# wq's group sums on VectorE and by accumulating transfers, squares between the attention steps, x units held back, LoRA's B on 128 rows

## The chip, the cores and the metric

One Trainium2 chip; the kernel runs on its 8 cores at once, each with its own 1024 tokens, without exchange between cores. The metric is the device time of the slowest core in microseconds (us). A core has five engines that run side by side and meet only at semaphores: TensorE (PE; PEld for its weight loads), VectorE (DVE), ScalarE (ACT), GpSimd (POOL) and SyncE (SP). SP and POOL also issue the transfers between HBM and on-chip memory.

## The reference

x is 4 x 2048 x 4096 in float32. Two layers follow each other, each added to its input:

```python
x = x + attn(layernorm(x), wq, wk, wv, wo)
x = x + ffn(layernorm(x), gate, kernel, bias, lora_A, lora_B, lora_A_shared, lora_B_shared)

# attn: 32 query heads in 4 groups over 8 key/value heads of 128
scores = einsum('bghqd,bhdk->bhqk', q, k) / sqrt(128)   # summed over the 4 groups g
values = softmax(scores) @ v;  return values @ wo        # values: b x s x 1024
# ffn: x @ kernel + bias + (x A_eff) B_eff + (x A_shared) B_shared
```

The einsum sums the queries of the four groups, so q is needed only as the sum of the four 128-column blocks of wq that belong to one key/value head.

## The kernel before

A core takes half of one sequence as its own 1024 tokens (512 per column block c) and needs keys and values of the other half as well.

**Front.** The 2048 tokens of x come in 8 units of 256 tokens, each in four transfers of 1 MB by SP (run_sync, L287): units 0 to 3 are the other half, 4 to 7 the own one. VectorE sums a unit (unit_sum), TensorE spreads the mean, VectorE subtracts it (unit_centre, L543) into xc, TensorE forms a gram for the variance. K, Q and V are jobs of 32 matmuls on centred x (kq, L907; vv, L921); 1/std is applied when a job is copied out of PSUM. Their weights come from GpSimd's queue as float32 and are stored as bf16 in five ring slots, in the order of SLICES (slice_in, two halves of 128x2048 each); a slice waits for the jobs that used its slot last. For each head's Q, the first group of wq lands in the ring and the other three in the two buffers qt (part_in); GpSimd adds them to the ring (q_add, L391, six adds per head) and counts p_qa, for which the Q job waits. GpSimd's queue is one list in program order: slices, parts, adds and the loads of wo for column sums (wo_sum_in).

**Steps.** 64 steps (8 heads x 8 query tiles) of attention. In step t TensorE makes the scores of t, then transposes P and multiplies it with V for t - 1; between these, at three places, stand quanta of the remaining K, Q and V jobs (FILL), in steps 57 to 64 items of the WO stage (WO_FILL). VectorE takes the maximum (L700), copies half of P transposed (L705), scales P_tm by 1/sum (L711). Behind the scale stand column sums of wo (WSUM_AT, L716) and products for LoRA's effective A and B (LORA_AT, L738), which wait for transfers. ScalarE makes the exp (L829), which releases the next scores.

**WO stage.** 66 items: for each c a mean item and 32 items of 8 matmuls (wo_item, L1025). VectorE adds x and subtracts the mean into xc2 (wo_work, L684, L688). ScalarE squares xc2 (square2, L813) and GpSimd adds the squares into accq2 (L503); add 33 (n == 32) waits for t_v2, which variance2(0) on TensorE raises after the first 32. Between later adds GpSimd issues A_cat and B_cat (n == 48) and the first slices of the FFN's matrix (ker_in at n = 52, 56, 60, and after the loop). TensorE runs variance2(0) after item ("w", 1, 3) and variance2(1) after the second ker block.

**FFN.** For 32 output blocks and two c: 32 matmuls (ker_main, L1110), one LoRA matmul over the 64 rows of B_cat and Ax (lora_b, L1113). VectorE scales and adds (L762, L767), SP stores.

Of the kernel before, what the change touches and what calls it, by code (L numbers as in the profile page):

```python
# [13 lines left out]
D = 4096  # L14
# [60 lines left out]
SLICES += [("v0", 0, 1), ("v1", 0, 1), ("k", 0, 1), ("q", 0, 1)]  # L75
# [15 lines left out]
ARRIVED = [SLOT[:n + 1].count(SLOT[n]) for n in range(len(SLICES))]  # L91
# [35 lines left out]
for _k in range(32):  # L127
    LORA_AT.setdefault(28 + _k * 28 // 32, []).append(_k)
WSUM_AT = {5 + w * 22 // 15: w for w in range(16)}


def build_nc():
# [67 lines left out]
    B_cat = sb("B_cat", [64, D], BF16, 36)  # L200
    A_cat = sb("A_cat", [128, 2048], BF16, 44)
    A3 = A_cat.rearrange("p (kc r) -> p kc r", r=64)
    Ax = sb("Ax", [64, 1024], BF16, 156)
# [38 lines left out]
    with contextlib.ExitStack() as stx:  # L242
# [26 lines left out]
        v_mc, v_m2, v_xn, v_c2, v_y = (mk(n) for n in ("v_mc", "v_m2", "v_xn", "v_c2", "v_y"))  # L269
# [4 lines left out]
        p_qa, p_q2 = mk("p_qa"), mk("p_q2")  # L274


        def run_sync(e):
            e.dma_start(out=idn[:, :], in_=ident).then_inc(d_id, 16)
            for u in range(8):
                for g in range(4):  # L280

                    if u == 3:
                        e.wait_ge(v_c, g + 1)
                    elif u > 3:
                        e.wait_ge(v_c, 4 * (u - 1) + g + 1)
                    sem = (d_xb if u == 1 else d_xb2 if u == 2 else d_x)[g]
# [19 lines left out]
            e.wait_ge(p_qa, 48)  # L306
# [48 lines left out]
        def run_gpsimd(e):  # L355
            n_q = [0]

# [9 lines left out]
            def part_in(i, a):  # L367

                if n_q[0] >= 2:
                    e.wait_ge(p_qa, n_q[0] - 1)  # L370
                n_q[0] += 1
                e.dma_start(out=qt_b[a % 2][:, :], in_=wq[i, 1 + a // 2][:, (a % 2) * 2048:(a % 2 + 1) * 2048]).then_inc(d_q[a % 2], 16)

            def q_begin(i):
                n = SL[("q", i, 1)]
                slice_in(n)
                if i == 0:
                    e.wait_ge(t_job, N_PH1)
                part_in(i, 0)
                part_in(i, 1)  # L380

            def q_add(i, a):
                n = SL[("q", i, 1)]
                hf = a % 2
                if a < 2:
                    e.wait_ge(d_w[SLOT[n]][hf], 16 * ARRIVED[n])
                e.wait_ge(d_q[hf], 16 * (3 * i + a // 2 + 1))
                if a >= 2:
                    e.wait_ge(p_qa, 6 * i + a - 1)
                dst = ring[SLOT[n]][:, hf * 2048:(hf + 1) * 2048]  # L390
                e.tensor_tensor(dst, dst, qt_b[hf][:, :], ALU.add).then_inc(p_qa, 1)  # L391
                if a < 4:
                    part_in(i, a + 2)
# [11 lines left out]
            e.wait_ge(d_x[3], 16)  # L405
            for n in range(1, 20):
# [5 lines left out]
            for a in range(6):  # L412
                q_add(0, a)
# [814 lines left out]
```

## Time and profile before

| | us |
|---|---|
| runs | 1618.41, 1586.87, 1591.18 |
| median | 1591.18 |
| profiled execution | 1593.38 |
| its span, slowest core (7) | 1591.2 |
| spans of the 8 cores | 1561.8 to 1591.2 |
| mean granted clock of TensorE, cores | 0.956 to 0.973 |
| busy: PE / DVE / ACT / POOL | 1426.5 / 793.9 / 290.0 / 411.7 |

The page of the profile is one execution on the slowest core. Busy times of the engines overlap; what a stage costs is seen in the waits of TensorE in that stage. A row of the timeline gives start, duration, engine, line, what is written from what, and in brackets how long the engine stood idle before it and who released it. POOL and SP rows with DMA_DIRECT2D are issues of transfers, not the transfers.

### The profile page before, as it was taken

What the parts mean: (1) busy time and instruction counts of PE and PEld (TensorE: products, weight loads), DVE (VectorE), ACT (ScalarE), POOL (GpSimd) and SP (SyncE); (2) the same over time, 40 slices, a digit from 0 to 9 for tenths busy, and PEclk for the clock granted to TensorE, in tenths of its full rate; (3) what the DMA queues carried; (4) which work ended last, traced back from release to release, by engine and by line L of the source; (5) the groups of instructions that cost most, each with busy time, mean ns of one, the idle gap of its engine ahead of it and who ended that gap; (6) DMA issues with size and microseconds to landing.
All of it is one profiled execution on the core that took longest, in us unless ns stands there. A gap on an engine that the chain in (4) does not pass through costs nothing.

```text
span 1591.2 us, 24700 instructions; the slowest of 8 cores (1561.8 to 1591.2 us)
## 1 busy us (share of the span) xinstructions
PE 1426.5 (90%) x9528; PEld 841.3 (53%) x9528; DVE 793.9 (50%) x792; ACT 290.0 (18%) x407; POOL 411.7 (26%) x334
## 2 busy tenths in 40 slices
PE   1689999996998889998779879769999999999998
PEld 1478579884575456656545435324444444444443
DVE  5465545235467587787777669647221211212122
ACT  0000001110243334433324424332000000000000
POOL 1000101035457267164650100878000000000000
PEclk9699999998998999999989989979999999999999
DMA  9915948691887987778662896918656656655521
GB/s 258 254 45 137 222 66 175 101 197 33 131 139 122 157 137 127 153 151 168 132 159 80 157 213 200 303 37 126 154 123 137 127 115 131 131 120 121 125 60 40
DMA packets 73662, 221.33 MB, mean 139 GB/s; under 512 B 15888, under 2 KB 15888, under 8 KB 67344
## 3 DMA queue, kind: packets, MB, share of 16 engines
q0 software_dynamic: 35264, 117.98, 44.5%
q1 hardware_dynamic: 38288, 101.78, 20.0%
q8 instruction: 81, 1.33, 0.3%
q14 instruction: 29, 0.24, 0.1%
HBM read 312.01 MB, written 25.69 MB: 212 GB/s over the span
## 4 chain that ended last, share of the span: by engine, by line
PE 65%; DMA 12%; DVE 8%; POOL 7%; issue 5%; ACT 2%; SPq 0%; DVEq 0%; POOLq 0%; ACTq 0%
PE psS L1110 19%; PE psF L1110 9%; PE psF L907 7%; PE psF L921 5%; PE psS L921 5%; PE psS L907 5%; DMA qt<-wq 5%; POOL ring L391 3%; POOL accq L503 3%; PE psF L1025 3%; DMA ring<-wk 2%; DVE stats L700 2%; ACT P_tm L829 2%; PE psS L1053 2%; PE psO L1081 2%
## 5 line engine op out<-in xcount | busy, mean ns | idle before, releaser
L907 PE MATMUL psF<-xc,ring 128*128 128x512 bf16 (+1 forms) x1184 | 270.5, 377 | 3.4 <-DVE xc L543 3.4
L391 POOL TENSOR_TENSOR ring<-ring,qt 128x2048 bf16<-128x2048 bf16 x48 | 203.8, 4247 | 120.8 <-DMA qt<-wq 120.3
L907 PEld LDWEIGHTS psF<-xc,ring 128*128 128x128 bf16 x1184 | 115.6, 101 | 117.1 <-issue 11.7
L762 DVE TENSOR_TENSOR psS<-psS,rB 128x512 f32<-128x512 f32 x44 | 30.8, 699 | 263.8 <-PE psS L1113 263.8
L1110 PE MATMUL psS<-xc,kbuf 128*128 128x512 bf16 x704 | 155.8, 379 | 2.6 <-DVE xt L684 2.6
L700 DVE TENSOR_REDUCE stats<-psS 128x1 f32<-128x2048 f32 x64 | 146.1, 2282 | 6.8 <-PE psS L1053 6.4
L921 PE MATMUL psF<-ring,xc 128*128 128x256 bf16 x1184 | 145.6, 281 | 0.0
L829 ACT ACTIVATE P_tm<-psS,stats 128x2048 bf16<-128x2048 f32 x64 | 125.8, 1965 | 79.8 <-DVE stats L700 77.7
L907 PE MATMUL psS<-xc,ring 128*128 128x256 bf16 (+1 forms) x672 | 107.2, 325 | 36.2 <-DMA ring<-wk 16.5
L492 POOL DMA_DIRECT2D kbuf<-ker x64 | 34.0, 534 | 377.9 <-PE psS L1113 238.3
L921 PEld LDWEIGHTS psF<-ring,xc 128*128 128x128 bf16 x1184 | 118.2, 101 | 20.7 <-issue 2.2
L1110 PEld LDWEIGHTS psS<-xc,kbuf 128*128 128x128 bf16 x704 | 67.2, 98 | 85.8 <-issue 8.0
L907 PEld LDWEIGHTS psS<-xc,ring 128*128 128x128 bf16 x672 | 70.4, 106 | 71.3 <-issue 44.2
L1110 PE MATMUL psS<-xc_1b,kbuf 128*128 128x512 bf16 x440 | 98.6, 379 | 0.0
L824 ACT ACTIVATE PT<-psT 128x1024 bf16<-128x1024 bf16 x64 | 65.5, 1024 | 173.6 <-PE psT L1064 173.6
L921 PE MATMUL psS<-ring,xc 128*128 128x256 bf16 x864 | 96.1, 273 | 0.0
L711 DVE TENSOR_SCALAR P_tm<-P_tm,stats 128x2048 bf16<-128x2048 bf16 x64 | 88.0, 1375 | 6.8
L503 POOL TENSOR_TENSOR accq<-accq,sq 128x512 f32<-128x512 f32 x62 | 87.7, 1415 | 11.6 <-ACT sq L813 3.7
L921 PEld LDWEIGHTS psS<-ring,xc 128*128 128x128 bf16 x864 | 84.4, 98 | 9.7
L543 DVE TENSOR_TENSOR xc<-stgA,acc 128x2048 bf16<-128x2048 f32 x24 | 64.9, 2766 | 24.5 <-PE psF L921 24.0
L762 DVE TENSOR_TENSOR psF<-psF,rB 128x512 f32<-128x512 f32 x20 | 14.0, 699 | 115.6 <-PE psF L1113 115.6
L1110 PE MATMUL psF<-xc,kbuf 128*128 128x512 bf16 x320 | 70.8, 379 | 0.0
(137 smaller groups left out, 1663.5 us busy)
## 6 DMA issues: line engine op xcount, KB each, us to landing
kbuf<-ker POOLq DMA_DIRECT2D x64, 512.0 KB, 8.0
stgA<-xln SPq DMA_DIRECT2D x24, 1024.0 KB, 13.4
qt<-wq POOLq DMA_DIRECT2D x48, 512.0 KB, 6.8
ring<-wk POOLq DMA_DIRECT2D x32, 512.0 KB, 15.3
ring<-wv POOLq DMA_DIRECT2D x32, 512.0 KB, 12.9
ring<-wq POOLq DMA_DIRECT2D x16, 512.0 KB, 12.9
wsb<-wo POOLq DMA_DIRECT2D x16, 512.0 KB, 9.0
lst<-lat SPq DMA_DIRECT2D x16, 512.0 KB, 6.4
```

The source lines that it names most:

```text
L391: e.tensor_tensor(dst, dst, qt_b[hf][:, :], ALU.add).then_inc(p_qa, 1)
L503: ins = e.tensor_tensor(accq2[:, :], accq2[:, :], sq2[n % 2][:, :], ALU.add)
L543: e.tensor_tensor(xc[:, LN_SLOT[u], g * 8:(g + 1) * 8, :], STG[u][g].rearrange("p (kc t) -> p kc t", t=256), acc[:, :].unsqueeze(1).to_bro ...
L700: e.tensor_reduce(nmx[:, t % 2:t % 2 + 1], psS[:, :], AX.X, ALU.max, negate=True).then_inc(v_mx, 1)
L711: e.tensor_scalar(P_tm[t % 2][:, :], P_tm[t % 2][:, :], r, None, ALU.mult).then_inc(v_p, 1)
L762: mine(e.tensor_tensor(src, src, rB[:, c * 512:(c + 1) * 512], ALU.mult))
L824: e.activation(PT[0][:, :], psTb[:, :], AF.Copy).then_inc(a_cp, 1)
L829: e.activation(P_tm[t % 2][:, :], psS[:, :], AF.Exp, bias=nmx[:, t % 2:t % 2 + 1], accum_out=sexp[:, t % 2:t % 2 + 1]).then_inc(a_e, 1)
L907: ins = e.matmul(dst, ring[w][:, kc * 128:(kc + 1) * 128], x, start=(kc == 0), stop=(kc == 31))
L921: ins = e.matmul(bank(BANK[n])[:, 0:256], xc[:, LN_SLOT[unit], kc, (t % 2) * 128:(t % 2 + 1) * 128], ring[SLOT[s]][:, (kc % 16) * 256:(kc ...
L1025: ins = e.matmul(dst, wo_sb[ft // 4][:, (ft % 4) * 1024 + kc * 128:(ft % 4) * 1024 + (kc + 1) * 128], O_fm[kc][:, c * 512:(c + 1) * 512], ...
L1110: e.matmul(bank(n % 6), kbuf[o % 5][:, kc * 128:(kc + 1) * 128], xc2(c, kc), start=(kc == 0), stop=False)
```

## The change

- SLICES takes head 0's q slice ahead of its v0, v1 and k slices. Its other three groups come as accumulating transfers into the ring (part_added), each half waiting for the one before it; the Q job of head 0 waits for the ring's own semaphore.
- For heads 1 to 7 the adds move from GpSimd to VectorE: 42 tensor_tensor in the steps that QADD_AT names (steps 0 to 49), behind the scale. part_in waits for v_qa. GpSimd's list is written anew without adds.
- WSUM_AT and LORA_AT begin later; LoRA's last product stands in step 56 and not in 55.
- SP issues x unit 1 only when the first half of slice 1 has landed and unit 2 when that of slice 3 has. GpSimd issues slices 0 and 1 at the third quarter of unit 0, 2 and 3 at that of unit 1, the rest at that of unit 2.
- square2 runs in steps 58 to 64, three WO items behind; sd2(0) comes after all squares. variance2(0) stands behind all WO items.
- B_cat and Ax get 128 rows, rows 64 to 127 set to zero by VectorE; lora_b uses all 128.

```diff
-SLICES += [("v0", 0, 1), ("v1", 0, 1), ("k", 0, 1), ("q", 0, 1)]
+SLICES += [("q", 0, 1), ("v0", 0, 1), ("v1", 0, 1), ("k", 0, 1)]
...
-    LORA_AT.setdefault(28 + _k * 28 // 32, []).append(_k)
-WSUM_AT = {5 + w * 22 // 15: w for w in range(16)}
+    LORA_AT.setdefault(30 + _k * 27 // 32, []).append(_k)
+WSUM_AT = {6 + w * 23 // 15: w for w in range(16)}
+QADD_AT = {}
+for _i, _ts in enumerate([(0, 1, 2, 3, 3, 4), (7, 8, 9, 10, 11, 12), (15, 16, 17, 18, 19, 20), (22, 23, 24, 25, 26, 27),
+                          (31, 32, 33, 34, 35, 36), (38, 39, 40, 41, 42, 43), (44, 45, 46, 47, 48, 49)]):
+    for _a, _t in enumerate(_ts):
+        QADD_AT.setdefault(_t, []).append((_i + 1, _a))
...
-    B_cat = sb("B_cat", [64, D], BF16, 36)
+    B_cat = sb("B_cat", [128, D], BF16, 36)
-    Ax = sb("Ax", [64, 1024], BF16, 156)
+    Ax = sb("Ax", [128, 1024], BF16, 156)
...
 # run_sync, before each x transfer
+                    if u in (1, 2) and g == 0:
+                        e.wait_ge(d_w[1 if u == 1 else 3][0], 16)
...
 # run_gpsimd
             def part_in(i, a):
-                if n_q[0] >= 2:
-                    e.wait_ge(p_qa, n_q[0] - 1)
-                n_q[0] += 1
+                k = 6 * (i - 1) + a
+                if k >= 2:
+                    e.wait_ge(v_qa, k - 1)
                 e.dma_start(out=qt_b[a % 2][:, :], in_=wq[i, 1 + a // 2][:, (a % 2) * 2048:(a % 2 + 1) * 2048]).then_inc(d_q[a % 2], 16)
...
-                e.tensor_tensor(dst, dst, qt_b[hf][:, :], ALU.add).then_inc(p_qa, 1)
...
+            def part_added(part):
+                n = SL[("q", 0, 1)]
+                for hf in (0, 1):
+                    e.wait_ge(d_w[SLOT[n]][hf], 16 * (ARRIVED[n] - 4 + part))
+                    e.dma_start(out=ring[SLOT[n]][:, hf * 2048:(hf + 1) * 2048], in_=wq[0, part][:, hf * 2048:(hf + 1) * 2048],
+                                accum_op=ALU.add).then_inc(d_w[SLOT[n]][hf], 16)
...
             e.wait_ge(d_x[2], 16)
             slice_in(0)
-            e.wait_ge(d_x[3], 16)
...
+            slice_in(1)
+            e.wait_ge(d_xb[2], 16)
+            slice_in(2)
+            slice_in(3)
+            e.wait_ge(d_xb2[2], 16)
+            for n in range(4, 17):
+                slice_in(n)
+            part_added(1)
+            slice_in(17)
+            slice_in(18)
+            part_added(2)
+            part_added(3)
+            slice_in(19)
+            slice_in(20)
+            slice_in(22)
+            slice_in(23)
+            part_in(1, 0)
+            part_in(1, 1)
+            slice_in(24)
+            wo_sum_in(0)
+            wo_sum_in(1)
+            slice_in(21)
+            part_in(1, 2)
...
 # run_vector, in step t, behind WSUM_AT and ahead of LORA_AT
+                for i, a in QADD_AT.get(t, []):
+                    n = SL[("q", i, 1)]
+                    k = 6 * (i - 1) + a
+                    if a < 2:
+                        e.wait_ge(d_w[SLOT[n]][a], 16 * ARRIVED[n])
+                    else:
+                        e.wait_ge(v_qa, k - 1)
+                    e.wait_ge(d_q[a % 2], 16 * (k // 2 + 1))
+                    dst = ring[SLOT[n]][:, (a % 2) * 2048:(a % 2 + 1) * 2048]
+                    e.tensor_tensor(dst, dst, qt_b[a % 2][:, :], ALU.add).then_inc(v_qa, 1)
...
+                if WO[w] == ("w", 1, 31):
+                    e.wait_ge(t_wo, 48)
+                    e.memset(B_cat[64:128, :], 0.0).then_inc(v_z, 1)
+                    e.memset(Ax[64:128, :], 0.0).then_inc(v_z, 1)
...
 # run_scalar, fills(t, place)
+                for w in WO_FILL.get((t, place), []):
+                    if w >= 3 and WO[w - 3][0] == "w":
+                        square2(32 * WO[w - 3][1] + WO[w - 3][2])
...
-            for w in range(len(WO)):
+            for w in range(N_WO_FILL - 3, len(WO)):
                 if WO[w][0] == "w":
                     square2(32 * WO[w][1] + WO[w][2])
-                if WO[w] == ("w", 1, 6):
-                    sd2(0)
+            sd2(0)
             sd2(1)
...
 # run_tensor
             for w in range(N_WO_FILL, len(WO)):
                 wo_item(w)
-                if WO[w] == ("w", 1, 3):
-                    variance2(0)
...
-                e.matmul(bank((2 * o + c) % 6), B_cat[0:64, o * 128:(o + 1) * 128], Ax[0:64, c * 512:(c + 1) * 512],
+                e.matmul(bank((2 * o + c) % 6), B_cat[:, o * 128:(o + 1) * 128], Ax[:, c * 512:(c + 1) * 512],
...
+            variance2(0)
             ker_main(0, 0)
```

## Rows read from the trace of the kernel before

**Rows 1.** Windows, steps: PE, PEld, DVE, ACT, POOL busy (instructions); clock, DMA share, GB/s

```profile
409.10:910.10 501.00, 448.86 (x3634) 289.81 (x3633) 362.07 (x300) 191.59 (x244) 224.96 (x134) 0.95 0.72 139
```

**Rows 2.** Waits of TensorE in the steps: us, times, longest

```profile
PE psO L1081 <- DVE PT L705: 23.0, 11, 5.9
PE psT L1064 <- DVE P_tm L711: 17.0, 11, 4.1
```

**Rows 3.** Timeline of GpSimd and VectorE in the steps

```profile
438.75 4.05 POOL L391 TENSOR_TENSOR ring<-ring,qt 128x2048 bf16<-128x2048 bf16 x1
439.35 4.00 DVE L711 TENSOR_SCALAR P_tm<-P_tm,stats 128x2048 bf16<-128x2048 bf16 x1
...
458.41 2.28 DVE L700 TENSOR_REDUCE stats<-psS 128x1 f32<-128x2048 f32 x1
...
466.24 2.28 DVE L700 TENSOR_REDUCE stats<-psS 128x1 f32<-128x2048 f32 x1
...
669.56 2.28 DVE L700 TENSOR_REDUCE stats<-psS 128x1 f32<-128x2048 f32 x1
...
674.42 0.75 DVE L711 TENSOR_SCALAR P_tm<-P_tm,stats 128x2048 bf16<-128x2048 bf16 x1
675.09 1.28 DVE L738 SCALAR_TENSOR_TENSOR lacc<-lst,stats,lacc 128x1024 f32<-128x1024 f32 x1
676.29 2.28 DVE L700 TENSOR_REDUCE stats<-psS 128x1 f32<-128x2048 f32 x1
...
869.29 2.28 DVE L700 TENSOR_REDUCE stats<-psS 128x1 f32<-128x2048 f32 x1
```

**Rows 4.** Groups by line on VectorE, in the steps

```profile
L711 DVE TENSOR_SCALAR P_tm<-P_tm,stats 128x2048 bf16<-128x2048 bf16 x55 | 81.2, 1477 | 5.9
```

**Rows 5.** Timeline of the first 60 us, GpSimd and TensorE

```profile
15.68 1.20 POOL L364 DMA_DIRECT2D ring<-wk  x2 [14.98 <-DMA stgA<-xln]
...
59.70 3.32 PE L907 MATMUL psS<-xc,ring 128*128 128x256 bf16 x16 [3.18 <-DMA ring<-wk]
```

**Rows 6.** Timeline of the own half's first jobs, 300 to 385

```profile
301.34 1.07 POOL L364 DMA_DIRECT2D ring<-wv  x2 [26.62 <-PE psS L921]
307.89 8.90 DVE L543 TENSOR_TENSOR xc<-stgA,acc 128x2048 bf16<-128x2048 f32 x4 [23.98 <-PE psF L921]
346.13 7.07 PE L907 MATMUL psF<-xc,ring 128*128 128x512 bf16 x32
355.62 20.46 DVE L543 TENSOR_TENSOR xc<-stgA,acc 128x2048 bf16<-128x2048 f32 x4 [0.17 <-DVE acc L535]
374.17 9.96 PE L907 MATMUL psS<-xc,ring 128*128 128x512 bf16 x32 [12.32 <-POOL ring L391]
```

**Rows 7.** Timeline of the WO stage's end, GpSimd and TensorE

```profile
999.18 47.17 POOL L503 TENSOR_TENSOR accq<-accq,sq 128x512 f32<-128x512 f32 x31
1046.63 2.04 PE L1092 MATMUL psT<-accq,onesf 128*128 128x512 f32 x2 [22.49 <-POOL accq L503]
1078.35 1.75 POOL L507 DMA_DIRECT2D A_cat<-last  x1
1101.56 7.07 PE L1110 MATMUL psS<-xc,kbuf 128*128 128x512 bf16 x32 [2.59 <-DVE xt L684]
```

**Rows 8.** Timeline of TensorE in the FFN

```profile
1205.47 0.39 PE L1113 MATMUL psF<-Ax,B_cat 64*128 64x512 bf16 x1
1205.79 7.08 PE L1110 MATMUL psS<-xc,kbuf 128*128 128x512 bf16 x32
```

**Rows 9.** DMA queues in the first 135 us: packets, MB, share

```profile
q1 hardware_dynamic: 2736, 16.84, 39.4%
q0 software_dynamic: 1440, 5.24, 22.5%
```

**Rows 10.** Landing of qt's transfers after their issue

```profile
DMA to landing us min/median/max: 5.3/6.8/24.3
```

**Rows 11.** Landing of ker's first slices, 1060 to 1140

```profile
DMA to landing us min/median/max: 6.1/8.1/11.9
```

## What the change will do: the prediction

> **What bounds the kernel now.** I read the clocks of the cores first (no die stands apart), then busy time by stage, TensorE's waits, and the timeline of each engine where TensorE waits. The attention steps are the largest stage: from the first scores at 409.1 to the last fill job at 910.1 TensorE is busy 448.9 of 501.0 us, VectorE 362.1 and GpSimd 225.0 [rows 1]. TensorE's named waits there are for VectorE: 23.0 us for PT copies, 17.0 for the scaled P_tm [rows 2]. The reason stands in the timeline: a GpSimd add of a wq group takes 4.05 us, and the P_tm scale that starts during it ends only with it, after 4.00 us; the same scale alone takes 0.75 [rows 3]. All 55 scales of the stage took 81.2 us, 1477 ns each [rows 4]; at 0.75 it would be 41.
>
> At the start TensorE waits for wk: the third K job's second half starts at 59.70, after a wk slice issued 44 us earlier queued among x units [rows 5]. At 361.9 TensorE waits 12.3 us for GpSimd's adds of head 0, and VectorE's centring of unit 7 takes 20.46 us beside those adds where unit 6 took 8.90 [rows 6]. At the end GpSimd's 31 adds of squares take 47.17 us after the steps; TensorE waits 22.5 us for them, and the first ker matmuls start at 1101.56 [rows 7]. From there TensorE is full, but each LoRA matmul over 64 rows occupies 0.32 us of its pitch, where a 128-row matmul of the same width takes 7.01/32 = 0.219 [rows 8].
>
> **The change part by part, in us.** The sum is made against the profiled execution's own 1593.4 (span 1591.2 and 2.2 around it); the median of the runs shown is 1591.2, so it stands for them.
>
> *x units held back.* In the first 135 us the DMA engines spent 39.4% on four x units and 22.5% on five wk slices [rows 9], so a unit costs 0.394*135/4 = 13.3 and a slice 6.1. Now slices 0 and 1 go alone behind unit 0: issued at 15.7 as before, they end near 30. Unit 1 goes at the first half of slice 1, about 28, and ends near 47; slices 2 and 3 are issued at its third quarter, 43.5, so slice 2 ends near 53.5. The third K job then ends at 55.6 instead of 63.0, and the mean of unit 1, queued behind it on TensorE, moves with it. Behind that point the chain of centring, K jobs and gram has no DMA wait, so the shift stays: -7.4. Unit 2 goes at slice 3's first half, about 57, and ends at 75; VectorE wants its last quarters only at 80, so the held-back unit is covered by 5 us; SP's unit 3, queued behind, has 20. Without the cover the part is worth 0; it can't be worth more than about 11.
>
> *wq of head 0.* It moves ahead in SLICES, and three accumulating transfers per half replace six adds. Gone are the 12.3 us, and 3 us by which the Q job behind the wait ran longer (9.96 against 7.07 of a K job) [rows 6]; centring unit 7 beside no add takes 8.9 and ends before its V job wants it. Less small reordering: -14.6. What is late next is K's slice, now issued behind the third part on GpSimd's queue. The K job ran at 346.1 and would be due at about 348. Slices 17 and 18 are issued at 301.3 as v slices were [rows 6], then part 2, while x unit 7 loads. No trace row has an accumulating transfer. At the price of a plain half (6.1/2 = 3.05) part 2 lands at about 330 and K's first half at 343: no wait. At twice that the K slice is 12 late. I take half as much again, 4.6: some 3 late. Part: -11.6, ends -14.6 and -2.6. The Trainium skill, "DMA: Bandwidth & Descriptors", Rules for kernel authors, says that an accumulate reads its destination and writes it later. By that rule a bf16 half is read besides its fp32 source, which points above the plain price; by it alone the sum would move by some 3 us. No row here shows it.
>
> *wq of heads 1 to 7.* 42 adds go to VectorE, one behind the scale in each of 42 places of steps 0 to 49. Not shown in the trace is a bf16 add from two SBUF tiles of 128x2048. Bounds: 0.75 (the scale, one bf16 tile of this size) and 2.2 (centring, 8.90/4, two inputs, as many elements). I take 1.25, nearest to lacc's 1.28 with two inputs and as many bytes [rows 3]. The Trainium skill, "VectorE: DVE Perf Modes", Side-by-side, gives about 1.22 for a two-input bf16 pass over 2048. By it the sum would be 1 us less.
> VectorE's chain of a step, start of one maximum to the next, is 4.86 to the scale, 0.67 for it, then what stands behind: 1.20 for a LoRA product, 6.73 in all [rows 3]. With an add 1.25 more: 8.0. A step with a wo sum takes 7.83 (458.41 to 466.24), so the sum takes 2.3 or less, with an add 9.1; over steps 6 to 29 (16 sums, 18 adds) the mean is 8.0. TensorE's own step is these 7.83. So the two are about even, and VectorE's single long steps fall into TensorE's 1.7 us of slack between an exp and the next scores. Steps 0 to 39: 40*7.83 = 313, and 5 where the slack runs out. In 40 to 47 TensorE has one job less, so VectorE sets 8.0: 65 with a doubled product. 48 and 49: 16. Together 399. DMA waits: 5 at the first steps, where 63 us of slices and parts queue within 60 us; 8 for lst at the first and 17th product; 5 elsewhere: 417. Before, steps 0 to 49 took 409.1 to 869.3 = 460 [rows 1, 3]. Part: -43. I checked the GpSimd queue's order by steps: each part is issued two steps (16 us) before its add, and landed in 6.8 at the median [rows 10]. The waits moved onto VectorE queue the next maximum, hence exp, hence scores behind them. The later LoRA places move the last product to step 56; x loads of the WO stage go one step later, but before they came only when the last wo loads (issued at 910) were through, so 0, at most +8.
>
> *Squares between the steps.* ACT's squares and GpSimd's adds now begin in step 58; 32 adds are done before c=0 ends, and the 22.5 wait goes. In the steps, three adds of 1.5 each can hold VectorE's scale: 0 to 12, I take +4. But variance2(0) now stands behind all WO items on TensorE, and GpSimd's 33rd add still waits for it, and the first ker loads stand on GpSimd's queue behind 20 more adds. So: WO resumes at 1046.6 - 22.5 = 1024.1; 28 items of 8 matmuls at 0.219 end at 1073.2, variance 1.0: 1074.2. Then one copy 0.8, 20 adds at 47.17/31 = 1.52 make 30.4, A_cat and B_cat issues 2.3 [rows 7], first half landing 6.1 [rows 11]: 1113.8. TensorE has idled 40 us, and as behind the 12.3 us wait [rows 6] the first 32 matmuls take some 3 longer. Against 1101.56: +15 by these rows, +12 if adds go at 1.4 with VectorE idle; I take +14. VectorE's two memsets and ACT's square root lie in that idle time: 0.
>
> *LoRA's B on 128 rows.* 62 matmuls behind 1124 at 0.32 - 0.219: -6.3; ends 0 (if the 0.1 isn't the row count) and -6.3. The rows added are zeros; nothing loads them.
>
> Sum: -7.4 - 11.6 - 43 + 4 + 14 - 6.3 = -50.3, so 1543.
>
> **Rivals.**
> 1. The accumulating transfers cost twice a plain one or more: K's slice and the Q job come 12 or more late. For it: no row prices them; against: 45 us lie between the issue at 301 and the K job at 346. 1593.4 - 50.3 + 9 = 1552, with threefold price 1565.
> 2. VectorE becomes the bound: the add runs at 2.2. 42*0.95 = 40 more on a chain that is even with TensorE, of which slack takes a quarter: 1573. For it: centring's row; against: lacc's, with the bytes of this add.
> 3. The end doesn't wait: no 40 us idle, WO runs into ker. Then -25 instead of +14: 1504. Against it: the waits named above, all in the code.
> 4. Slower than before: VectorE waits for each part. Two buffers and one add per step leave a transfer 16 - 0.6 - 1.25 = 14 us; each us above costs one per pair, 21 pairs. It eats the gain from a landing of 14 + 50/21 = 16.4 and is 2% slower (1625) from 18. For it: the longest landing was 24.3; against: the median 6.8 [rows 10], DMA share 0.72 [rows 1].
> 5. Holding x back does nothing, since unit 1 comes as much later as slice 2 comes earlier: 1550.
>
> **Chances.** Forecast (1530 to 1558) 0.58; rival 1 0.12; rival 2 0.12; rival 3 0.05; rival 4 0.07; rival 5 0.06. Range 1518 to 1572: it leaves out most of 3, 4 and half of 2. A measurement tells about 2% here: faster by over 2% is below 1559.4. Forecast 0.56 of 0.58, rival 1 0.06, 3 0.05, 5 0.05: 0.72; same 0.23; slower 0.05.
>
> **What would show it.** The third K job's end near 56; Q of head 0 without a wait and the first scores near 390; the scale's mean near 0.8 and adds near 1.25; steps of about 8; no wait at variance2(0) but 35 to 40 us in front of the first ker matmul, released by ker's transfer, with GpSimd's second run of adds in it; LoRA's matmuls at 0.22. A wait for qt on VectorE beyond 20 us in sum, or a wait for k in front of head 0, would make it wrong.

## The result, and the profile after

| | us |
|---|---|
| runs of the changed kernel | 1565.53, 1567.99, 1599.95, 1660.69 |
| profiled execution, and its span (core 5) | 1565.5, 1563.9 |
| spans of the 8 cores | 1544.3 to 1563.9 |
| ratio to the kernel before | 0.9865, 95% interval 0.9825 to 0.9905 |

The ratio compares undisturbed runs only; in the two longest runs one die ran at a lower clock, and they lift the median to 1583.97. The change is a gain of 1.35%, less than the 2% that decides here, so it counts as the same, though the interval leaves out 1. By the profiled executions it is 1593.38 - 1565.53 = 27.85 us, where 50.3 were predicted.

The windows of both kernels, cut at the first scores, the maxima of steps 50, 56 and 63 and the first ker matmul (columns as in [rows 1]), show where. Before:

```profile
409.10:869.30 460.20, 410.70 (x3331) 267.76 (x3330) 333.91 (x272) 173.99 (x223) 222.80 (x130) 0.95 0.72 138
869.30:918.80 49.50, 42.01 (x348) 24.59 (x345) 34.84 (x45) 20.85 (x25) 4.28 (x8) 1.00 0.79 159
918.80:983.60 64.80, 56.00 (x386) 30.84 (x387) 48.26 (x64) 21.84 (x27) 0.00 (x0) 0.92 0.79 210
983.60:1101.60 118.00, 92.65 (x459) 43.00 (x457) 79.91 (x101) 45.26 (x70) 89.31 (x67) 0.90 0.60 157
1101.60:1591.20 489.60, 484.09 (x2178) 208.22 (x2178) 99.89 (x131) 3.02 (x5) 35.57 (x64) 1.00 0.53 117
```

After:

```profile
392.10:831.90 439.80, 402.34 (x3332) 264.36 (x3330) 316.02 (x311) 174.36 (x223) 46.30 (x86) 0.97 0.76 142
831.90:884.60 52.70, 42.73 (x333) 24.76 (x330) 33.68 (x36) 20.53 (x25) 4.33 (x8) 0.94 0.71 155
884.60:958.20 73.60, 59.66 (x406) 32.37 (x407) 55.13 (x75) 30.19 (x43) 19.86 (x15) 0.88 0.74 191
958.20:1085.10 126.90, 88.99 (x455) 41.90 (x453) 78.07 (x103) 30.82 (x49) 59.09 (x47) 0.87 0.50 136
1085.10:1563.90 478.80, 473.24 (x2178) 214.19 (x2178) 99.28 (x130) 7.70 (x12) 42.48 (x70) 1.00 0.56 122
```

| stage | before | after | difference | predicted |
|---|---|---|---|---|
| to the first scores | 409.1 | 392.1 | -17.0 | -19.0 |
| steps 0 to 49 | 460.2 | 439.8 | -20.4 | -43 |
| steps 50 to 55 | 49.5 | 52.7 | +3.2 | 0 |
| steps 56 to 62 | 64.8 | 73.6 | +8.8 | +4 |
| last step and WO's end, to ker | 118.0 | 126.9 | +8.9 | +14, with 3 of ker's first block |
| FFN | 489.6 | 478.8 | -10.8 | -6.3 |
| sum | 1591.2 | 1563.9 | -27.3 | -50.3 |

The stall of P_tm behind GpSimd's adds [rows 2, 3] is gone. The groups of VectorE in steps 0 to 49 answer to [rows 4]: the scale takes 753 ns instead of 1477, and an add 1217:

```profile
L748 DVE TENSOR_TENSOR ring<-ring,qt 128x2048 bf16<-128x2048 bf16 x42 | 51.1, 1217 | 17.2 <-DMA qt<-wq 17.2
L723 DVE TENSOR_SCALAR P_tm<-P_tm,stats 128x2048 bf16<-128x2048 bf16 x50 | 37.7, 753 | 6.0 <-DVE stats L721 0.9
```

What took its place stands in the waits of the same stretch (total, times, longest). TensorE's wait for P_tm of [rows 2] no longer appears, and its wait for PT fell from 23.0 to 15.2. VectorE now waits for transfers (qt takes the parts of wq, lst the inputs of LoRA's products):

```profile
PE psO L1114 <- DVE PT L717: 15.2, 6, 6.1
PE psF L953 <- DMA ring<-wv: 7.1, 2, 5.6
...
DVE ring L748 <- DMA qt<-wq: 17.2, 3, 9.9
...
DVE lacc L757 <- DMA lst<-lbt: 6.5, 1, 6.5
DVE lacc L760 <- DMA lst<-lat: 4.7, 4, 2.1
...
DVE lacc L757 <- DMA lst<-lat: 2.9, 1, 2.9
```

VectorE's four lines sum to 31.3 us (17.2 + 6.5 + 4.7 + 2.9). TensorE's 7.1 for wv lie in step 2, beside VectorE's longest wait, and are not added. Rows of the changed kernel's timelines in order of time; the text below goes through them:

```profile
52.99 6.36 PE L939 MATMUL psS<-xc,ring 128*128 128x256 bf16 x32 [11.45 <-DMA ring<-wk]
...
300.40 1.86 POOL L388 DMA_DIRECT2D ring<-wq  x2
327.66 0.86 POOL L388 DMA_DIRECT2D ring<-wq  x1 [25.41 <-DMA ring<-wq]
...
402.07 0.53 POOL L381 DMA_DIRECT2D qt<-wq  x1 [7.89 <-DVE ring L748]
...
424.52 1.22 DVE L748 TENSOR_TENSOR ring<-ring,qt 128x2048 bf16<-128x2048 bf16 x1 [9.89 <-DMA qt<-wq]
...
861.88 1.28 DVE L760 SCALAR_TENSOR_TENSOR lacc<-lst,stats,lacc 128x1024 f32<-128x1024 f32 x1 [7.88 <-DMA lst<-lbt]
...
909.81 0.69 DVE L696 TENSOR_TENSOR xt<-xt,psF 128x512 f32<-128x512 f32 x1 [8.38 <-DMA xt<-xres]
...
928.84 4.62 POOL L515 TENSOR_TENSOR accq<-accq,sq 128x512 f32<-128x512 f32 x3 [4.00 <-ACT sq L843]
929.47 1.18 DVE L723 TENSOR_SCALAR P_tm<-P_tm,stats 128x2048 bf16<-128x2048 bf16 x1
931.36 0.98 DVE L700 TENSOR_TENSOR xc<-xt,mB 128x512 bf16<-128x512 f32 x1
...
1049.34 22.36 POOL L515 TENSOR_TENSOR accq<-accq,sq 128x512 f32<-128x512 f32 x16
1079.36 1.11 POOL L504 DMA_DIRECT2D kbuf<-ker  x2
1085.08 9.05 PE L1141 MATMUL psS<-xc,kbuf 128*128 128x512 bf16 x32 [37.09 <-DMA kbuf<-ker]
...
1132.34 7.07 PE L1141 MATMUL psF<-xc,kbuf 128*128 128x512 bf16 x32
1139.24 0.38 PE L1144 MATMUL psF<-Ax,B_cat 128*128 128x512 bf16 x1
1139.46 2.75 PE L1141 MATMUL psF<-xc_1a,kbuf 128*128 128x512 bf16 x12
```

The third K job ends at 59.35. Part 2 of head 1 is issued at 402.07 and its add begins at 424.52, 22.5 us later, with a wait of 9.89. In the steps in which the WO stage begins the scale takes 1.18 and the subtract 0.98 beside GpSimd's adds of squares, where both kernels show 0.75 and 0.69 without them. At the end TensorE waits 37.09 us for ker, whose first transfer stands on GpSimd's queue behind 20 adds (16 of them in the row of 22.36). A LoRA matmul holds its slot on TensorE for 0.22 us, from its start to that of the next matmul.

### The profile page after: what moved, and what is told of

It reads as the page before. It is cut to its first block, busy times and chain, and to the rows that moved or that the text cites. A ratio compares the mean times of both kernels' runs of the same rounds, so it can differ in the third digit from the quotient of the medians.

```text
span 1563.9 us, 24688 instructions; the slowest of 8 cores (1544.3 to 1563.9 us)
## 1 busy us (share of the span) xinstructions
PE 1402.5 (90%) x9528; PEld 841.6 (54%) x9528; DVE 767.7 (49%) x836; ACT 288.4 (18%) x407; POOL 205.4 (13%) x286
## 4 chain that ended last, share of the span: by engine, by line
PE 66%; DMA 13%; DVE 9%; issue 5%; ACT 3%; POOL 2%; DVEq 0%; SPq 0%; ACTq 0%; POOLq 0%
PE psS L1141 20%; PE psF L1141 9%; PE psF L939 8%; PE psF L953 6%; PE psS L939 5%; PE psS L953 4%; DVE stats L712 3%; PE psS L1058 3%; ACT P_tm L863 3%; PE psF L1058 2%; PE psS L1086 2%; DMA ring<-wq 2%; DMA ring<-wk 2%; DMA ring<-wv 2%; DMA lst<-lbt 2%
## 5 line engine op out<-in xcount | busy, mean ns | idle before, releaser
L939 PE MATMUL psF<-xc,ring 128*128 128x512 bf16 (+1 forms) x1184 | 266.6, 373 | 4.0 <-DVE xc L555 3.1
L939 PEld LDWEIGHTS psF<-xc,ring 128*128 128x128 bf16 x1184 | 114.2, 100 | 116.3 <-issue 11.7
L953 PE MATMUL psF<-ring,xc 128*128 128x256 bf16 x1184 | 140.9, 275 | 7.1 <-DMA ring<-wv 7.1
L515 POOL TENSOR_TENSOR accq<-accq,sq 128x512 f32<-128x512 f32 x62 | 83.9, 1353 | 35.7 <-ACT sq L843 28.6
L1141 PEld LDWEIGHTS psS<-xc_1b,kbuf 128*128 128x128 bf16 x440 | 43.1, 98 | 51.9
L1114 PE MATMUL psO<-PT,V_oth 128*128 128x128 bf16 x512 | 41.0, 226 | 32.7 <-DVE PT L717 32.4
L1058 PE MATMUL psF<-O_fm,wo_sb 128*128 128x512 bf16 x296 | 69.0, 380 | 0.2
## 6 DMA issues: line engine op xcount, KB each, us to landing
stgA<-xln SPq DMA_DIRECT2D x24, 1024.0 KB, 15.1
ring<-wq POOLq DMA_DIRECT2D x22, 512.0 KB, 10.9
```

Source lines behind the costliest of these rows:

```text
L515: ins = e.tensor_tensor(accq2[:, :], accq2[:, :], sq2[n % 2][:, :], ALU.add)
L939: ins = e.matmul(dst, ring[w][:, kc * 128:(kc + 1) * 128], x, start=(kc == 0), stop=(kc == 31))
L953: ins = e.matmul(bank(BANK[n])[:, 0:256], xc[:, LN_SLOT[unit], kc, (t % 2) * 128:(t % 2 + 1) * 128], ring[SLOT[s]][:, (kc % 16) * 256:(kc ...
L1058: ins = e.matmul(dst, wo_sb[ft // 4][:, (ft % 4) * 1024 + kc * 128:(ft % 4) * 1024 + (kc + 1) * 128], O_fm[kc][:, c * 512:(c + 1) * 512], ...
L1114: ins = e.matmul(psO[:, 0:128], V_blk(blk, h * 128, (h + 1) * 128), PT[blk // 8][:, (blk % 8) * 128:(blk % 8 + 1) * 128], start=(blk == 0) ...
L1141: e.matmul(bank(n % 6), kbuf[o % 5][:, kc * 128:(kc + 1) * 128], xc2(c, kc), start=(kc == 0), stop=False)
```

## The experiments

The second table says what each run edits. e3, e4, e8 and e11 leave out part of the sums, so what they return is not the reference's result; they only price a piece. Comparisons of steps go by the start of one maximum on VectorE to the next, as a mean over the 8 cores, since single cores differ: steps 0 to 49 take 436 to 459 us on the cores of the kernel before and 426 to 438 on those of the changed one. The windows and waits that are shown below are of the slowest core of each run; where a gain is read from them, the mean of the cores stands beside it.

| step | before | after | e5 | e3 | e2 | e9 | e12 |
|---|---|---|---|---|---|---|---|
| 2 | 8.03 | 16.57 | 7.85 | 16.58 | 16.40 | 7.85 | |
| 3 | 8.50 | 10.82 | 8.47 | 8.61 | 11.00 | 8.47 | |
| 12 | 8.22 | 12.47 | 8.86 | 8.86 | 12.49 | 8.86 | |
| 30 | 7.07 | 10.91 | 11.41 | 7.76 | 11.26 | 11.32 | |
| 43 | 9.28 | 12.71 | 13.15 | 11.12 | 12.79 | 13.69 | 18.07 |
| 52 | 6.74 | 12.55 | 12.41 | 13.15 | 12.64 | 12.52 | 12.80 |
| 56 | 6.60 | 9.29 | 9.29 | 9.29 | 9.29 | 9.29 | 6.61 |
| 57 | 19.20 | 21.78 | 21.55 | 21.74 | 21.49 | 21.19 | 18.63 |
| 60 | 7.91 | 8.63 | 8.63 | 8.63 | 7.91 | 8.63 | 8.63 |

| run | edit | profiled, us | ratio to before, 95% interval |
|---|---|---|---|
| the change | all edits | 1565.5 | 0.9865 (0.9825 to 0.9905) |
| e1_variance_back | changed kernel, variance2(0) back at its old place | 1529.4 | 0.9627 (0.9566 to 0.9688) |
| e2_squares_old | changed kernel, the whole edit on squares undone | 1550.4 | 0.9735 (0.9676 to 0.9794) |
| e3_parts_small | changed kernel, parts of wq with an eighth of their bytes | 1553.0 | 0.976 (0.972 to 0.980) |
| e4_adds_small | changed kernel, adds over 64 of 2048 columns | 1549.3 | 0.9746 (0.9699 to 0.9793) |
| e5_order | changed kernel, another order of GpSimd's list | 1552.7 | 0.977 (0.9725 to 0.9815) |
| e6_rows128 | kernel before, LoRA's B on 128 rows | 1570.0 | 0.9926 (0.9898 to 0.9954) |
| e7_x_held | kernel before, x units held back | 1580.9 | 0.9947 (0.9927 to 0.9967) |
| e8_plain0 | changed kernel, head 0's transfers plain | 1570.1 | one run, no ratio |
| e9_back_order | changed kernel, e1 and e5 together | 1518.4 | 0.9536 (0.946 to 0.9612) |
| e10_head0 | kernel before, head 0 by accumulating transfers | 1592.9 | 1.0025 (0.9999 to 1.005) |
| e11_small_all | e3, and lst with an eighth of its bytes | 1549.2 | 0.9739 (0.9698 to 0.978) |
| e12_lora_55 | e9, and LoRA's last product back in step 55 | 1512.5 | 0.9549 (0.9529 to 0.9568) |

**The steps: which waits, and why.** e3 shrinks the parts' transfers, e11 those of lst as well, e4 shrinks the adds, e5 changes only the order of GpSimd's list.

```diff
 # e3_parts_small, all parts but the first two; e11 also lst: 128 of 1024 columns, all but the first two
-                e.dma_start(out=qt_b[a % 2][:, :], ...
+                e.dma_start(out=qt_b[a % 2][:, 0:256], ...
 # e4_adds_small
-                    e.tensor_tensor(dst, dst, qt_b[a % 2][:, :], ALU.add).then_inc(v_qa, 1)
+                    e.tensor_tensor(dst[:, 0:64], dst[:, 0:64], qt_b[a % 2][:, 0:64], ALU.add).then_inc(v_qa, 1)
 # e5_order, GpSimd's list
             slice_in(20)
-            slice_in(22)
             slice_in(23)
             part_in(1, 0)
             part_in(1, 1)
-            slice_in(24)
-            wo_sum_in(0)
-            wo_sum_in(1)
+            slice_in(22)
             slice_in(21)
             part_in(1, 2)
             part_in(1, 3)
-            slice_in(25)
             part_in(1, 4)
             part_in(1, 5)
+            slice_in(24)
+            wo_sum_in(0)
+            slice_in(25)
+            wo_sum_in(1)
...
             part_in(2, 4)
+            part_in(2, 5)
+            wo_sum_in(5)
             slice_in(26)
             slice_in(27)
-            wo_sum_in(5)
-            part_in(2, 5)
```

> On the changed kernel only GpSimd's list is reordered: slices 24 and 25 and the first two wo loads behind the last part of head 1, slices 26 and 27 behind the last part of head 2. Theory W (waits): the missing gain of the steps lies in transfers that queue in the wrong order; VectorE's waits for qt fall from 17.2 us to under 6, TensorE's wait for wv from 7.1 to under 3, the kernel is 14 to 20 us shorter (1546 to 1552). Rival V (work): the steps are bound by VectorE's own work, a wait that goes here turns up behind it; 0 to 5 us.

The window of steps 0 to 49 and VectorE's waits for transfers in it, of e5:

```profile
389.20:817.30 428.10, 398.77 (x3332) 262.84 (x3331) 315.84 (x311) 174.14 (x223) 48.46 (x90) 0.98 0.78 146
...
DVE lacc L757 <- DMA lst<-lbt: 6.4, 1, 6.4
DVE lacc L760 <- DMA lst<-lat: 5.0, 3, 2.3
DVE ring L748 <- DMA qt<-wq: 4.5, 3, 1.6
DVE lacc L757 <- DMA lst<-lat: 4.2, 1, 4.2
```

The stage falls by 439.8 - 428.1 = 11.7 (11.9 in the mean of the cores), VectorE's wait for qt from 17.2 to 4.5, and TensorE's for wv is gone. The whole run is 12.8 us shorter, a little less than the 14 to 20 that were expected. The same bytes go over the same queue, and the DMA share is higher (0.78 against 0.76). So steps 2, 3 and 12 waited because other transfers stood ahead of the parts, not for want of bandwidth. The waits for lst stay, 15.6 in all.

> On the changed kernel every qt transfer but the first two brings 256 of 2048 columns; the adds keep their full width, so Q is not the reference's. Theory W (waits): VectorE's 17.2 us of waits for qt go, TensorE's 7.1 for wv as well, steps 0 to 49 fall from 439.8 to 412 to 420. Rival V (work): the adds themselves set the pace, 433 to 440.

> As e3_parts_small, and every lst transfer but the first two brings 128 of 1024 columns, so LoRA's A and B are not the reference's either. Theory W: the waits for lst (14 us in steps 0 to 49, 8 in step 52) go too; steps 0 to 49 come to 398 to 406, near the 399 that the prediction counted without waits, and steps 50 to 55 from 52.7 to 43 to 46. Rival V: no more than 5 us better than e3_parts_small.

The windows of e3 and of e11:

```profile
392.20:815.20 423.00, 391.60 (x3282) 262.79 (x3331) 315.81 (x312) 174.59 (x223) 46.83 (x86) 0.98 0.53 105
```

```profile
393.20:813.20 420.00, 389.96 (x3284) 261.95 (x3333) 315.77 (x312) 174.65 (x223) 46.79 (x86) 0.98 0.48 80
...
DVE ring L750 <- DMA qt<-wq: 7.4, 1, 7.4
DVE lacc L759 <- DMA lst<-lbt: 3.6, 1, 3.6
```

In the mean of the cores, e3's stage is 12.9 us shorter than the changed kernel's. With an eighth of the parts' bytes step 30 loses its wait for lst (10.91 to 7.76) and 43 some of it: the parts' bytes delay lst's loads, though SP issues those and GpSimd the parts. Step 2 stays at 16.58, as the slices ahead of part (1, 2) are all still there; that wait is e5's.

Less bytes for lst itself bring 3 us more on the slowest cores, but 0.8 in the mean of the cores, which is nothing beside what cores differ by. So e11 missed what was expected of it: its stage takes 420.0 and not 398 to 406, and its steps 50 to 55 take 50.7 and not 43 to 46. In step 52 a wait for lst of 5.1 remains in the mean (5.7 in the changed kernel, none in the one before), so lst's own size is not what it waits for. The traces point to the places of LoRA's products. In the changed kernel step 51 holds two of them, so the load for step 52 is issued only 1.2 us ahead of that step, behind four wo loads of 1 MB that go 2.8 us ahead of it; it lands after 12.4 us, where the three loads before it took 3.3 to 3.9. In the kernel before the wo loads go at the same place (1.6 us ahead), but the load for step 52 is issued 8.2 us ahead and lands in 3.9. No run takes one of the two products out of step 51, so this cause is not shown by an experiment.

What the waits stand on can be read on every core: the time from the first maximum to that of step 50, less VectorE's waits for transfers in it. It is 404.8 to 408.7 on the eight cores of the changed kernel, whose stages take 426 to 438, 404.7 to 406.5 in e5, 407.5 to 410.3 in e3 and 407.3 to 410.1 in e11. So the waits cost their whole length (25.2 in the mean of the changed kernel's cores, 31.3 on the slowest), what they stand on is about 407, and it is by these waits that the cores of the changed kernel differ. From the first scores on, 1.5 us earlier, it is 439.8 - 31.3 = 408.5 on the slowest core.

> On the changed kernel the 42 adds take 64 of 2048 columns, the transfers stay whole, so Q is not the reference's. 51 us of VectorE work shrink to about 8. Theory W: steps 0 to 49 (439.8) lose only what exceeds TensorE's own 7.83 per step, 8 to 20 us, and the waits for qt stay near 17. Rival V: they lose 35 to 45.

Its window and group:

```profile
392.90:813.90 421.00, 398.14 (x3329) 264.26 (x3328) 275.05 (x312) 173.45 (x223) 46.04 (x86) 0.97 0.80 149
...
L748 DVE TENSOR_TENSOR ring<-ring,qt 128x64 bf16<-128x64 bf16 x42 | 7.7, 184 | 18.8 <-DMA qt<-wq 18.8
```

VectorE's work falls by 51.1 - 7.7 = 43.4, the waits for qt stay (18.8), and the stage falls by 18.8, or 14.4 in the mean of the cores. So between 0.33 and 0.43 of the adds' time stands on the path with the transfers as they are. Part of what the shorter adds free goes into longer waits: in the mean of the cores VectorE's waits for transfers grow from 25.2 to 31.2. Less these waits the stage falls from 406.6 to 386.1, by 20.5 us, nearly half of the adds' time. TensorE and VectorE are thus near even here, as the prediction had it, and slack swallows the other half.

**The end.** e1 puts variance2(0) back, e2 undoes the whole edit on squares.

```diff
 # both, run_tensor
             for w in range(N_WO_FILL, len(WO)):
                 wo_item(w)
+                if WO[w] == ("w", 1, 3):
+                    variance2(0)
...
-            variance2(0)
             ker_main(0, 0)
 # e2 also, run_scalar: no square2 in fills(t, place), and
-            for w in range(N_WO_FILL - 3, len(WO)):
+            for w in range(len(WO)):
```

> One edit on the changed kernel: variance2(0) goes back behind WO item (w, 1, 3). Theory (order of the end): TensorE's 37.1 us wait for ker's first transfer comes only from GpSimd's 33rd add waiting for a variance2(0) that stands behind all WO items. Then the wait falls below 5 us, GpSimd's adds 33 to 64 run beside the 28 items, and the profile is 30 to 37 us shorter than the changed kernel's 1565.5 (1528 to 1536). Rival (contention): adds beside VectorE's 28 items slow both so much that ker's first transfer is still late; then only 10 to 20 us are gained (1545 to 1556).

> On the changed kernel the whole squares part is undone: squares only behind the steps, variance2(0) and sd2(0) at their old places; the rest of the change stays. Theory: this part cost the changed kernel 8.8 us in steps 56 to 63 (8.63 per step where it was 7.9) and 8.9 behind them, so without it the kernel is 12 to 18 us shorter (1548 to 1554), with a 22 us wait at variance2(0) and none at ker, and steps 58 to 62 at 7.9. Rival: the longer steps come from the LoRA product that moved to step 56, then steps 58 to 62 stay at 8.6 and only 9 are gained.

The first ker matmul of e1, on core 4, whose last maximum lies at 956.0:

```profile
1050.99 7.07 PE L1143 MATMUL psS<-xc,kbuf 128*128 128x512 bf16 x32 [3.14 <-DVE xt L696]
```

and variance2(0) in e2:

```profile
1018.74 2.04 PE L1122 MATMUL psT<-accq,onesf 128*128 128x512 f32 x2 [22.52 <-POOL accq L515]
```

In e1 variance2(0) waits 1.8 us for the adds and ker no longer for its load (what is left are 3.14 for VectorE, 2.59 before), and the end takes 95.0 us instead of 126.9 (before: 118.0). The adds then run beside VectorE's items, and the rival of a still late ker falls. In e2 the 22.5 of [rows 7] is back, and the end takes 115.9; steps 59 to 62 are at 7.91 again, so it was the squares that lengthened them and not LoRA's product in step 56. So starting the squares in the steps is worth 116 - 95 = 21 us at the end and costs 3 in the steps (8.63 instead of 7.91 in each of steps 59 to 62), and moving one call of two matmuls turned that into a loss: at the end 32 us lie between e1 and the change.

**The parts at the start, each alone on the kernel before.** e7 has only the x units held back, e10 only head 0 by accumulating transfers (the rest of GpSimd's list as before, with its adds); e8 is the changed kernel with those transfers plain.

```diff
 # e8_plain0, part_added
-                    e.dma_start(out=ring..., in_=wq[0, part]..., accum_op=ALU.add).then_inc(d_w[SLOT[n]][hf], 16)
+                    e.dma_start(out=ring..., in_=wq[0, part]...).then_inc(d_w[SLOT[n]][hf], 16)
```

> On the kernel before only x units 1 and 2 are held back and the first weights issued earlier. The prediction: 7.4 us shorter, the third K job ending at 55.6. What the changed kernel's trace suggests: it ends at 59.3 instead of 63.0, so 3 to 5 us. Rival: nothing, since unit 1 comes as much later.

```profile
54.75 3.19 PE L913 MATMUL psS<-xc,ring 128*128 128x256 bf16 x16 [12.73 <-DMA ring<-wk]
58.55 1.91 PE L913 MATMUL psS<-xc,ring 128*128 128x256 bf16 x16 [0.61 <-DMA ring<-wk]
```

The third K job ends at 60.5 instead of 63.0 [rows 5] on the slowest cores, and at 58.9 instead of 63.5 in the mean, 4.6 us earlier. The first scores come 6.0 us earlier in the mean (403.5 against 409.5), and the ratio says 8.4, with an interval of 5.3 to 11.6. That is more than the 3 to 5 expected.

> On the kernel before only head 0's q slice moves ahead and its groups are accumulated by transfers; GpSimd keeps the adds of heads 1 to 7. The prediction: 11.6 us shorter, the first scores near 397.5; without a late K slice 14.6. Rival: the transfers accumulate so slowly that K's slice is late by 10 and nothing is left.

The first scores come 9.4 us earlier (400.1), and steps 0 to 49 take 12.0 more (460.0 against 448.0): all is lost again, in step 5 (21.12 against 8.61). There TensorE's Q job of head 1 waits for GpSimd's adds. They begin at 428.0, where the kernel before has its first one at 422.6: slices 21 to 23 and the parts stand ahead of them, and slice 21 waits on GpSimd's queue until 401.82 for its slot. With the new order of SLICES that slot belongs to head 0's q slice, whose job is the last before the first scores. So nothing is left, as the rival had it, but the K slice is late by 2.9 us in the mean (TensorE's wait for wk), not by 10:

```profile
401.82 2.12 POOL L364 DMA_DIRECT2D ring<-wv  x4 [59.22 <-PE psF L912]
...
454.96 3.57 PE L912 MATMUL psF<-xc,ring 128*128 128x512 bf16 x8 [12.18 <-POOL ring L389]
```

> On the changed kernel head 0's six accumulating transfers become plain ones into the same place, so its Q is not the reference's. It prices the accumulation: part 2's first half is issued at 300.4 and landed by 327.7. If accumulating costs half as much again as a plain half (4.6 against 3.05), part 3 can be issued 3 to 6 us earlier; at twice the price 6 to 12 earlier; at the plain price not at all. The span stays within 3 us in all three cases, since K's first job waits under 1 us.

```profile
300.29 1.09 POOL L388 DMA_DIRECT2D ring<-wq  x2
326.97 0.53 POOL L388 DMA_DIRECT2D ring<-wq  x1 [25.58 <-DMA ring<-wq]
```

From the issue of part 2 to the issue of part 3, which waits for part 2's first half, pass 26.7 us with plain transfers and 27.3 with accumulating ones (327.66 - 300.40 above); in the mean of the cores it is 23.8 and 23.9. The first scores are at 391.4 in the mean, against 391.1. TensorE's wait for K's slice is 0.3 us in the mean of the changed kernel and 0.0 here. So the accumulation costs the start next to nothing. But these parts stand behind slices 17 and 18. Part 1, with little ahead of it, shows a price. From issue to landing its two halves take, in the changed kernel and then in e8:

```profile
DMA to landing us min/median/max: 7.5/8.3/9.1
```

```profile
DMA to landing us min/median/max: 6.7/7.0/7.3
```

In the mean of the cores the first half lands after 7.7 us accumulating and 6.5 plain, the second after 8.7 and 6.7, and for neither half do the cores of the two runs overlap. The price of an accumulating half is thus 1.2 to 2.1 us where little stands ahead, and is not seen behind a queue.

**LoRA on 128 rows alone, on the kernel before.**

> On the kernel before only B_cat and Ax get 128 rows (zeros below) and lora_b uses them. The prediction: 62 matmuls gain 0.1 each, 6.3 us. What the changed kernel's trace suggests: the 32 matmuls behind a LoRA matmul take 6.90 instead of 7.01 as well, so 0.21 each, 13 us (1580 from 1593).

The LoRA matmuls of e6, and after them the row that follows [rows 8] in the kernel before:

```profile
1206.70 0.38 PE L1118 MATMUL psS<-Ax,B_cat 128*128 128x512 bf16 x1
1206.91 7.07 PE L1115 MATMUL psS<-xc,kbuf 128*128 128x512 bf16 x32
1213.82 0.38 PE L1118 MATMUL psS<-Ax,B_cat 128*128 128x512 bf16 x1
```

```profile
1212.80 0.39 PE L1113 MATMUL psS<-Ax,B_cat 64*128 64x512 bf16 x1
```

The slot falls from 0.32 to 0.21, and the 32 matmuls behind it also fall, from 1212.80 - 1205.79 = 7.01 to 6.91. A 64-row matmul thus cost 0.1 before and 0.1 behind itself: 62 * 0.2 = 12.4. The FFN of e6 takes 477.7 to 479.5 us on the cores against 489.5 to 491.3, and the ratio 0.9926 is 11.8 us.

**What beats both.** e9 has the edits of e1 and e5 together. e12 adds one: LoRA's last product is back in step 55.

```diff
 # e12_lora_55, against e9_back_order
-    LORA_AT.setdefault(30 + _k * 27 // 32, []).append(_k)
+    LORA_AT.setdefault(30 + _k * 26 // 32, []).append(_k)
```

> e1_variance_back and e5_order together. If both theories hold and the parts don't touch each other, 45 to 55 us shorter than the changed kernel (1511 to 1521); if rival V holds, no better than e1_variance_back alone by more than 5.

> The version with variance2(0) back in its place and GpSimd's list in the new order (e9_back_order, 1518.2), with one edit: LoRA's products spread over 26 steps from step 30 instead of 27, so that the last one stands in step 55 again. Theory A, the last product in step 56 holds up the WO stage: behind it stand the cast of lacc, the store of s_lb and, on SP's queue, all loads of x for the WO stage, so these go a step late. Then step 56 falls from 9.3 to about 6.6, VectorE's wait for x in step 57 (8.4) shrinks to what it was before (some 6 to 9 in two waits), steps 50 to 62 take about 121 instead of 126, and the time is 1513 to 1515. Theory B, as the prediction had it: x lands when the queue of earlier transfers is through, whenever it is issued. Then the wait in step 57 grows by what step 56 loses, steps 50 to 62 stay at 126, and the time is 1517 to 1520.

The gains of e1 and e5 add up: 36.1 + 12.8 = 48.9 us against 47.1 measured between the change and e9, by the profiled executions. In e12 steps 56 and 57 fall by 2.7 and 2.6. Step 55 gives 2.6 of it back (7.33 to 9.89), so that steps 50 to 62 go from 125.5 to 121.7 in the mean, as theory A has it and theory B does not. In the mean the first load of x is issued 6.7 us earlier, counted from the maximum of step 55, and lands 4.7 earlier. One part of theory A missed: VectorE's wait for x in step 57 does not shrink (8.3 in e9, 8.5 in e12). What shrinks there is its wait for TensorE's mean item, from 4.9 to 2.8, since the tiles mB that this item needs are written behind the last product and so also come a step earlier. By the ratios e9 and e12 can't be told apart; step 43, in which the new spread puts two products, grew by 4.4, and steps 0 to 49 by 2.0.

## Why the prediction was wrong

**The step that failed** is the sum for wq's adds on VectorE, above all its last term: "DMA waits: 5 at the first steps, ... 8 for lst at the first and 17th product; 5 elsewhere". These 18 us were 31.3: 12.0 in steps 2 and 3, 10.0 at lst's two places (steps 30 and 43), 9.3 elsewhere, and each of them counts in full. The ground given for it was also wrong: "each part is issued two steps (16 us) before its add, and landed in 6.8 at the median". That median [rows 10] is of a list in which GpSimd's own adds of 4 us keep the issues apart. With the adds gone from that engine it issues slices 22, 23, 24 and 21, two parts and two wo loads between 378.5 and 393.1, and part (1, 2) behind them lands after 22.4 us. The tail of the same row (24.3) was the fitting one, and rival 4's arithmetic (14 us to land, each us above costs one) gives 8 for this part, which is about its wait of 9.89; it held for three parts of 42, not for all. e5 shows the cause of these waits for qt: the same transfers in another order, 11.7 us less. For lst e3 shows that most goes with the parts' bytes (11.2 to 3.9 us in the mean of the cores). The prediction's own sign, over 20 us of waits for qt, did not come (17.2); the waits for lst, 14.1, made up the rest.

The rest of that sum, 399, was 408.5. VectorE's "single long steps fall into TensorE's 1.7 us of slack", for which it charged 5, was too kind: by e4 the adds cost 14 to 19 with the waits as they come, and 20.5 without them. 13.3 of waits and 9.5 of this make up the stage's miss of 22.8 on the slowest core; in the mean of the cores, with waits of 25.2, the two are about 7 and 9. The terms that carry the sum were right in size: the adds at 1217 ns (1.25 taken), the scale at 753. The Trainium skill, "VectorE: DVE Perf Modes", Side-by-side, has about 1.22 for the add; the trace agrees with its 1217 ns.

That this one stage accounts for the whole miss is luck: the start and steps 50 to 62 came out 10.0 us worse than predicted, the end and the FFN 9.6 us better.

**Rivals.** 2 (the add at 2.2 us) fell with 1217 ns, though its time, 1573, was nearer than the forecast. 1 fell with e8: by the accumulation nothing in the change comes late that counts. The forecast's own price, 1.5 us above a plain half, is near what part 1 shows (1.2 and 2.1), and the 3 us by which it made K's slice late came in e10 (2.9 in the mean of the cores), but hardly in the change (0.3; 0.0 in e8). The Trainium skill, "DMA: Bandwidth & Descriptors", Rules for kernel authors, says that an accumulate reads its destination and writes it later; the trace agrees with these 1.2 and 2.1 us. 5 fell with e7. 3 is e1, a version that the change didn't make: predicted 39 us below the forecast, measured 36 below the change.

**Start.** -17.0 against -19.0. The x part gave 6.0 in the mean of the cores, where 7.4 were predicted by the third K job alone. That job explains only 4.6 of it; where the other 1.4 come from is not shown, so part of this nearness is luck. The forecast has slice 1's first half land at 28; in the change unit 1, which waits for it, is issued at 31.14, and its 16.6 us to landing fit neither the unit price of 13.3 nor the 19 between 28 and 47. Head 0 gave 9.4 (11.6). What the prediction didn't see is that this gain is worth nothing on its own: e10 loses it in step 5. The change issues slices 22 and 23 ahead of 21, at 378.52, which would avoid this; that this order is why the gain counts there was not tried alone.

**Steps 50 to 62.** +12.0 against +4. Squares beside VectorE cost 3.1 (e2), near the +4. What e2 leaves is 9.9 above the kernel before (122.7 against 112.8 in the mean), and it goes with LoRA's places, set to "0, at most +8": 3.8 by e12 for the last product and, as the traces suggest and no run shows, the 5.7 of the wait in step 52. The clause that x's loads go "one step later, but before they came only when the last wo loads (issued at 910) were through" does not hold: in the kernel before the first of them lands 6.8 us ahead of the last wo load (mean of the cores), and in e12, issued a step earlier, it landed earlier.

**End.** The wait in front of ker was 37.09, inside the 35 to 40; GpSimd's adds ran at 22.36/16 = 1.40, and ker's first block took 9.05 instead of 7.07, 2 more where the prediction had 3. With +8.9 and +2.0 it is 10.9 for the +14. The edit on squares as a whole costs 1565.5 - 1550.4 = 15.1 by e2; predicted were 4 + 14.

**LoRA.** The mechanism was right and the term half its size: -12 instead of -6.3, for it counted the 64-row matmul's own slot and not the 32 behind it. The Trainium skill, "TensorEngine Tiling (Array Packing)", Key Properties, has TensorE drain when the tiling mode changes; by that rule both changes are paid, into the 64 rows and out of them, and the trace agrees with 0.1 us for each. That the cost is such a drain and nothing else of the 64 rows is not shown.

## What to carry to other kernels

When compute moves off an engine that also issues transfers, its issues bunch: price each transfer by what then stands ahead of it on that queue, not by the median landing of the old list, and go through the list in the order in which consumers want it. A wait that is taken away in front of a queue is only worth what the next item of that queue allows (e10). A time added to an engine that is nearly even with the one that sets the pace is paid in part (about half of it here, e4), but a wait for a transfer on that engine was paid in full. Moving one call to the end can cost more than the edit that it belongs to brings (e1: 32 us against 21). When a few odd-shaped matmuls stand in a stream of equal ones, look at the pitch of the matmuls behind them too.

## What the runs showed of the hardware

- GpSimd's float32 adds slow VectorE only in part: 0.75 became 1.18 and 0.69 became 0.98 beside adds of 1.54, where [rows 3] has a bf16 add of 4.05 hold the scale for 4.00.
- An accumulating transfer of float32 into bf16 (128x2048) landed 1.2 to 2.1 us later than a plain one where little stood ahead of it, and showed no price behind a queue (e8, one execution on 8 cores).
- Half of what a 64-row matmul costs between 128-row ones falls on the matmuls behind it (e6).
- Cores with the same program differ by 23 us in steps 0 to 49 before the change and by 12 after it. After it they differ by VectorE's waits for transfers: less these, by 4. Why transfers land later on some cores was not tried.
